# A graph network kernel: four gather slots in the splines, dense steps of the hops in a new order, copies of x and the attributes at the end of the setup

## The edit

Splines 2 and 3 gather into four slots instead of two, and GpSimd's dense addition of a block comes three blocks behind the gather instead of one. In the `hop_gather` stages the order of the due steps within a slot is another on TensorE and VectorE, and two steps move to another slot: the normalisation of y (stage 2 to 1) and the last residual (13 to 14). In the setup x and the 16 attributes are copied last, behind the loads of the first four blocks' attributes and source rows; four blocks of x are fetched there instead of ten, and the other six at the start of layer 0. Layer 0 loads attributes and source rows into four slots instead of two, and writes the permuted attributes eight blocks later.

```diff
-XRING, AHEAD = 12, 10
+XRING, AHEAD, FIRST = 12, 10, 4
+def load_rows(e, g, i):
+    r = i % RING
+    for q in range(Q):
+        e.dma_start(g["att"][32 * q:32 * q + 32, r].rearrange("p c d -> p (c d)"),
+                    g["attr3"][i * P + q * EC:i * P + q * EC + P, :].rearrange("c d -> (c d)").partition_broadcast(32)).then_inc(g["gotatt"][r], 16)
+    for q in range(Q):
+        e.dma_start(g["row"][:, r, q * P:(q + 1) * P], g["srcflat"][i * P + q * EC:i * P + q * EC + P].partition_broadcast(P)).then_inc(g["gotrow"][r], 16)
 # setup, sync
             e.wait_ge(s["flat"], 96)
+            e.wait_ge(s["tails"], 32)
+            for i in range(RING):
+                load_rows(e, g, i)
 # setup, scalar
-            e.wait_ge(s["idx"], 16 * 10)
-            e.dma_start(g["table"][0:N, :]..., a["x"]...).then_inc(g["copied"], 16)
-            e.dma_start(g["attr16"][0:E, :]..., a["attr16"]...).then_inc(s["attr"], 16)
             e.wait_ge(s["vec"], 16 * len(early))
...
-            e.wait_ge(s["attr"], 32)
+            e.wait_ge(s["shift"], 32)
+            for r in range(RING):
+                e.wait_ge(g["gotatt"][r], 64)
+                e.wait_ge(g["gotrow"][r], 64)
+            e.dma_start(g["table"][0:N, :]..., a["x"]...).then_inc(g["copied"], 16)
+            e.dma_start(g["attr16"][0:E, :]..., a["attr16"]...).then_inc(g["attrs"], 16)
 # setup, gpsimd
-            for i in range(AHEAD):
+            for i in range(FIRST):
                 fetch_x(e, g, i)
 # layer0, sync: load(i) fills slot (i + RING) % RING once block i is used
-                after(e, s["gau"], i - 1)
-                after(e, s["lo"], i - 1)
...
+                if i + RING < BLOCKS:
+                    after(e, s["gau"], i + 1)
+                    after(e, s["lo"], i + 1)
+                    load_rows(e, g, i + RING)
-            staged(e, (0, load), (0, weights))
+            staged(e, (0, weights), (0, load), (XRING - 4, kept))
 # layer0, gpsimd
+            for i in range(FIRST, AHEAD):
+                fetch(i)
 # spline
-            gx, v, lk = sb(c, "gx", [P, 2, Q, F]), sb(c, "v", [P, P]), sb(c, "lk", [P, P])
+            gx, v, lk = sb(c, "gx", [P, RING, Q, F]), sb(c, "v", [P, P]), sb(c, "lk", [P, P])
-                gather(e, s, k, i, g["ptrI"], g["runs"][0], gx, s["ex"])
+                gather_ring(e, s, i, g["ptrI"], g["runs"][0], gx, s["ex"])
-            staged(e, *([(0, sources)] if l > 1 else []), (1, dense))
+            staged(e, *([(0, sources)] if l > 1 else []), (RING - 1, dense))
-                after(e, s[f"got{k}"], 64 * j)
+                landed(e, s, i)
-                e.matmul(px[:, :], gx[:, k, :, :], ident, start=False, stop=True).then_inc(s["ex"], 1)
+                e.matmul(px[:, :], gx[:, i % RING, :, :], ident, start=False, stop=True).then_inc(s["ex"], 1)
```

More of the change, by code:

```diff
@@ L324, in setup @@
         real = sb(c, "real", [HR, 2, P])
-        p3r = g["HDW"][0:HR, 34:37].rearrange("p b w c -> p (b w c)").rearrange("p (h c) -> p h c", h=2)
+        p3r = g["HDW"][0:HR, 33:36].rearrange("p b w c -> p (b w c)").rearrange("p (h c) -> p h c", h=2)
         et = sb(c, "et", [P, ROWS])
@@ L391, in _ @@
             e.dma_start(g["attr16"][E:EP, :].rearrange("(p n) f -> p (n f)", p=120), zero[0:120, 0:80]).then_inc(s["pads"], 16)
-            e.wait_ge(s["idx"], 16 * 10)
-            e.dma_start(g["table"][0:N, :].rearrange("(p n) f -> p (n f)", p=XP), a["x"].rearrange("(p n) f -> p (n f)", p=XP)).then_inc(g["copied"], 16)
-            e.dma_start(g["attr16"][0:E, :].rearrange("(p n) f -> p (n f)", p=1000), a["attr16"].rearrange("(p n) f -> p (n f)", p=1000)).then_inc(s["attr"], 16)
             e.wait_ge(s["vec"], 16 * len(early))
@@ L398, in _ @@
             e.activation(sg, sg, ACT.Sqrt).then_inc(s["sg"], 1)
-            e.wait_ge(s["attr"], 32)
+            e.wait_ge(s["shift"], 32)
+            for r in range(RING):
+                e.wait_ge(g["gotatt"][r], 64)
+                e.wait_ge(g["gotrow"][r], 64)
+            e.dma_start(g["table"][0:N, :].rearrange("(p n) f -> p (n f)", p=XP), a["x"].rearrange("(p n) f -> p (n f)", p=XP)).then_inc(g["copied"], 16)
+            e.dma_start(g["attr16"][0:E, :].rearrange("(p n) f -> p (n f)", p=1000), a["attr16"].rearrange("(p n) f -> p (n f)", p=1000)).then_inc(g["attrs"], 16)
             e.wait_ge(s["pads"], 80)
@@ L611, in layer0 @@
     with ExitStack() as c:
-        s = sems(c, nc, "l0", "const bsame blast perm vec wcd same g hit cp pk ws base bk sent row0 row1 att0 att1 " + ln_sems("e")
+        s = sems(c, nc, "l0", "const bsame blast perm vec wcd same g hit cp pk ws base bk sent " + ln_sems("e")
                  + " xt gau g2 g3 ex m mw hi r1 mid lo sc eq cb ld0 ld ld2 ld3 addi sum av pad")
@@ L621, in layer0 @@
         x, sq, sd, h, m = (sb(c, n, [P, P]) for n in ("x", "sq", "sd", "h", "m"))
-        att = g["HDW"][:, 30:33].rearrange("p b w c -> p (b w c)").rearrange("p (k c d) -> p k c d", k=2, d=3)
         gq, gs = sb(c, "gq", [P, 3, P]), sb(c, "gs", [P, P])
         picked, found = sb(c, "picked", [P, Q, P]), sb(c, "found", [P, Q, PART])
-        row, S = sb(c, "row", [P, 2, Q * P]), sb(c, "S", [P, Q, Q * P], BF16)
+        S = sb(c, "S", [P, Q, Q * P], BF16)
         one, rest = sb(c, "one", [P, 1], BF16), sb(c, "rest", [P, 1, Q, F])
@@ L651, in weights, with kept @@
                         e.dma_start(dst, src).then_inc(s["wcd"], 16)
+            def kept(i, k, j):
+                if i == 0:
+                    e.wait_ge(g["attrs"], 16)
+                with nc.allow_non_contiguous_dma(reason="one word per feature"):
                     e.dma_start(g["attrP"].rearrange("p (q b d) -> b p q d", q=Q, d=DE)[i],
@@ L753, in squares @@
             def squares(i, k, j):
-                after(e, s[f"att{k}"], 64 * j)
+                e.wait_ge(g["gotatt"][i % RING], 64 * (i // RING + 1))
                 after(e, s["g3"], i)
@@ L757, in squares @@
                 for d in range(3):
-                    mm = e.activation(gq[:, d, :], att[:, k, :, d], ACT.Square, bias=V[f"mu{d}"], scale=V[f"sg{d}"])
+                    mm = e.activation(gq[:, d, :], g["att"][:, i % RING, :, d], ACT.Square, bias=V[f"mu{d}"], scale=V[f"sg{d}"])
                 mm.then_inc(s["gau"], 1)
@@ L823, in shared @@
                 copy(e, sc[:, :], tiles(g["srcE"], i)).then_inc(s["sc"], 1)
-                after(e, s[f"row{k}"], 64 * j)
+                e.wait_ge(g["gotrow"][i % RING], 64 * (i // RING + 1))
                 after(e, s["sc"], i + 1)
@@ L827, in shared @@
                 for q in range(Q):
-                    e.tensor_scalar(S[:, q, :], row[:, k, :], sc[:, q:q + 1], None, ALU.is_equal).then_inc(s["eq"], 1)
+                    e.tensor_scalar(S[:, q, :], g["row"][:, i % RING, :], sc[:, q:q + 1], None, ALU.is_equal).then_inc(s["eq"], 1)
                 after(e, s["hit"], Q * (i - 1))
                 for h in range(2):
-                    e.tensor_scalar(G[:, k, h, :], row[0:HR, k, :], g["tops"][:, h:h + 1], None, ALU.is_ge).then_inc(s["g"], 1)
+                    e.tensor_scalar(G[:, k, h, :], g["row"][0:HR, i % RING, :], g["tops"][:, h:h + 1], None, ALU.is_ge).then_inc(s["g"], 1)
                 for q in range(Q):
@@ L1079, in spline @@
     with ExitStack() as c:
-        s = sems(c, nc, f"sp{l}", GATHER + " yi0 yi1 yi2 yi3 yo0 yo1 ex ev lk ey hs zs t1 t4 cf tt ttc y prod red m mw "
+        s = sems(c, nc, f"sp{l}", GATHER4 + " yi0 yi1 yi2 yi3 yo0 yo1 ex ev lk ey hs zs t1 t4 cf tt ttc y prod red m mw "
                  "zh zr zv zl zy st ag")
@@ L1501, in dense_tensor @@
     s, BD = d["s"], g["BD"]
-    i = due(t, 4)
+    i = due(t, 12)
     if i is not None:
[L1504 to L1513, removed]
+        e.wait_ge(s["ga"], i + 1)
+        e.matmul(d["pab"][:, 0:NB], BD["w2aB"], d["h2"][i % 2], start=True, stop=True).then_inc(s["pb"], 1)
     i = due(t, 13)
@@ L1520, in dense_tensor @@
         e.matmul(d["po"][:, 0:NB], BD["w2bB"], d["gb"], start=False, stop=True).then_inc(s["o"], 1)
[L1521 to L1524, removed]
     i = due(t, 11)
@@ L1529, in dense_tensor @@
         e.matmul(d["pab"][:, 0:NB], BD["w2aA"], d["h2"][i % 2], start=True, stop=True).then_inc(s["pa"], 1)
+    i = due(t, 4)
+    if i is not None:
+        dense_variance(e, g, d, 1, i)
+    i = due(t, 5)
+    if i is not None:
+        after(e, s["h2"], i - 1)
+        dense_spread(e, g, d, 1, i)
+    i = due(t, 8)
+    if i is not None:
+        dense_variance(e, g, d, 2, i)
     i = due(t, 9)
@@ L1533, in dense_tensor @@
         dense_spread(e, g, d, 2, i)
+    i = due(t, 15)
+    if i is not None:
+        e.wait_ge(s["o2"], i + 1)
+        for n in range(4):
+            mm = e.transpose(d["po"][0:NP, n * P:(n + 1) * P], d["o"][:, n, :], g["ident"])
+        mm.then_inc(s["ot"], 1)
     i = due(t, 7)
@@ L1538, in dense_tensor @@
         e.matmul(d["cen2"][:, 0:NB], g["centre"], d["x"][i % 3], start=True, stop=True).then_inc(s["cen2"], 1)
[L1539 to L1542, removed]
```

(19 more changed lines are left out.)

## What the kernel has to compute

```python
edge_index = jnp.stack([src, dst])
h = jnp.maximum(_layernorm(x, axis=-1), 0.0)
x = x + _L0(h, edge_index, edge_attr_3, ...)    # segment_sum(h[dst] * gaussian(attr_3), src) @ W.T + b
h = jnp.maximum(_layernorm(x, axis=-1), 0.0)
x = x + _L1(h, edge_index, edge_attr_3, ...)    # three spline convolutions:
#   msg = sum over 8 corners of basis * (h @ W[k])[src]
#   h = batchnorm(leaky(segment_mean(msg, dst) + h @ R + b) + h)   (no leaky in the third)
h = jnp.maximum(_layernorm(x, axis=-1), 0.0)
x = x + _L2(h, edge_index)                      # three hops: h = segment_sum(norm * h[src], dst); mean of 4 states
h = jnp.maximum(_layernorm(x, axis=-1), 0.0)
x = x + _L3(h, edge_index, edge_attr_16, ...)   # edge MLP, segment mean by dst, node MLP
```

## The kernel as it stood

| what | before |
|---|---|
| median of three runs | 4745.24 us |
| profiled execution, its own time | 4746.48 us |
| its span | 4744.5 us |
| TensorE busy | 2937.2 us (62%) |
| VectorE busy | 2932.0 us (62%) |
| GpSimd busy | 2713.0 us (57%) |
| ScalarE busy | 1726.6 us (36%) |
| DMA | 284.97 MB, mean 60 GB/s |

### Profiler output for the unedited kernel

The page is one execution under the profiler, slowest core; times in us unless marked ns, Lnnn a source line. Parts: engine busy times, 40 slices in busy tenths (PEclk is TensorE's granted clock), DMA queues, the critical chain, the costliest instruction groups (busy, mean ns, idle before and its releaser), DMA issues. The chain is left out here.

```text
span 4744.5 us, 48715 instructions
## 1 busy us (share of the span) xinstructions
PE 2937.2 (62%) x12009; PEld 1788.9 (38%) x12009; DVE 2932.0 (62%) x6999; ACT 1726.6 (36%) x3915; POOL 2713.0 (57%) x2708
## 2 busy tenths in 40 slices
PE   1566553445568855777658874654877777567644
PEld 1444442222223332333333343332444444456543
DVE  2777773656579996777879986663443344455421
ACT  1555552323345523334235532321443443122211
POOL 3788866666633364545566656654453454555465
PEclk9655566666689997889989996565897888688766
DMA  7333332333322214555146633996674665322000
GB/s 182 57 51 51 49 51 56 85 92 88 94 79 79 76 35 54 59 59 63 34 64 74 78 48 41 62 63 62 71 77 56 69 77 59 27 29 27 8 10 9
DMA packets 371112, 284.97 MB, mean 60 GB/s; under 512 B 127330, under 2 KB 369924, under 8 KB 370151
## 3 DMA queue, kind: packets, MB, share of 16 engines
q0 software_dynamic: 92896, 35.52, 24.0%
q1 hardware_dynamic: 275678, 229.23, 17.1%
q10 hardware_dynamic: 2264, 17.12, 1.1%
HBM read 165.54 MB, written 132.81 MB: 63 GB/s over the span
## 5 line engine op out<-in xcount | busy, mean ns | idle before, releaser
L202 POOL DMA_INDIRECT gx<-runs,ptrI x800 | 759.0, 949 | 631.6 <-DVE hm L1882 228.6
L1161 PE MATMUL py<-Wl,TT 128*128 128x512 f32 x1200 | 631.1, 636 | 127.6 <-DVE prod L1249 118.3
L189 POOL DMA_INDIRECT gx<-runs,ptrI x400 | 380.9, 952 | 140.3 <-issue 94.1
L1249 DVE TENSOR_TENSOR prod<-py,cf 128x512 f32<-128x512 f32 x600 | 410.5, 684 | 47.0 <-issue 24.7
L1258 DVE TENSOR_REDUCE msg<-prod 128x32 f32<-128x512 f32 x600 | 410.9, 685 | 27.3
L687 POOL DMA_INDIRECT table<-av,ai x200 | 326.4, 1632 | 112.8 <-issue 55.5
L1161 PEld LDWEIGHTS py<-Wl,TT 128*128 128x128 f32 x1200 | 214.5, 202 | 403.6 <-DVE prod L1249 214.6
L174 DVE RECIPROCAL sd<-sd 128x256 f32<-128x256 f32 (+1 forms) x150 | 222.5, 1483 | 137.4 <-issue 71.5
L733 PE MATMUL ps<-MSG,G 100*128 100x257 bf16 (+2 forms) x1200 | 213.9, 361 | 105.8 <-ACT found L779 67.9
L2048 POOL DMA_INDIRECT out_x<-ot,outI x200 | 195.6, 978 | 142.1 <-ACT ot L2103 85.2
L1113 POOL TENSOR_TENSOR zv<-zv,yz 128x500 f32<-128x500 f32 x100 | 124.5, 1245 | 259.3 <-DVE zv L1240 182.3
(11 more groups left out here) (400 smaller groups left out, 7916.6 us busy)
## 6 DMA issues: line engine op xcount, KB each, us to landing
yz<-yf SPq DMA_DIRECT2D x150, 250.0 KB
yf<-zv SPq DMA_DIRECT2D x150, 250.0 KB
runs<-ag SPq DMA_DIRECT2D x300, 64.0 KB, 1.5
gx<-runs,ptrI POOLq DMA_INDIRECT x1200
row<-srcflat SPq DMA_DIRECT2D x200, 64.0 KB
xi<-xsd SPq DMA_DIRECT2D x100, 128.0 KB
table<-in_x ACTq DMA_DIRECT2D x1, 12500.0 KB, 43.9
tb<-table SPq DMA_DIRECT2D x50, 250.0 KB
```

The costliest lines, as they stand in the source:

```text
L189: e.indirect_dma_start(dst[:, k, q, :], None, src, index_column(table, i, q)).then_inc(s[f"got{k}"], 16)
L202: e.indirect_dma_start(dst[:, r, q, :], None, src, index_column(table, i, q)).then_inc(s[f"got{r}"], 16)
L1161: e.matmul(py[bank[q]][:, :], TT[:, k, q, :], Wl[:, :, :], start=True, stop=True).then_inc(s["y"], 1)
L1249: e.tensor_tensor(prod[:, q % 2], py[bank[q]][:, :].rearrange("p (f k) -> p f k", f=F), bc_first(cf[:, k, q].rearrange("p a b -> p (a b)") ...
```

## Expected

Each gain came from waiting shown by the engine setting the pace in that place (VectorE in spline 2, GpSimd in layer 0). 70 + 15 + 20 + 35 = 140 us, from 4745 to 4605 us, between 4520 and 4695.

## Measured

The kernel now needs 2.5% less time.

The changed kernel takes 4627.85 us (median of 8 runs, 4614.06 to 4649.92) where the one before took 4746.61 in the same series: the ratio is 0.9749, with a 95% interval of 0.9724 to 0.9773, about 119 us less.

What follows compares the result with a forecast made beforehand.

Steps and rivals of the forecast that it cites:

- Spline 2: Spline 2: gathers start about two blocks sooner, so VectorE's wait behind late gathers goes; 1.4 us a block, 70 us.
- Spline 3: Spline 3: no leaky step on the path to the gathers; 15 us allowed, an estimate.
- Start: Setup and layer 0: with the copies last, layer 0 begins sooner, but the first addition awaits x's copy; 20 us.
- Hops: Later hops: independent matmuls ahead and y's normalisation earlier cut TensorE's stalls; 35 of 94 us, some returning as later waits.
- The strongest way to end slower: Whole kernel: x's copy delays additions 30 us, hop chain lengthens, gathers stay late; about 4790 us; slower 0.04.
- The longer root-and-spread chain: Hops, part of the slower case: the new order lengthens this chain by half a microsecond in 100 blocks.

## Review

### Why the prediction was right, and where two of its terms were not

The forecast was 4605 us, 140 us less, in four terms; measured were 4627.85 us, 119 us less, within the range of 4520 to 4695. The main cause is the order of work on GpSimd in spline 2: the indirect gathers no longer stand behind a dense addition that itself waits for VectorE. With nothing but the addition moved to three blocks behind, the kernel took some 101 us less. The parts of the change in kernels of their own (splines 54, setup and layer 0 26, hops 19) add up to 99 us, against 119 for the whole; the interval of the first alone is 21 us to either side.

- **Spline 2: 70 us forecast, 69.6 measured in the traces, but as the sum of two effects.** The forecast read 1.4 us a block from VectorE's wait behind late gathers (49.5 us in 36 blocks), and named four slots and the later addition together as the cure. VectorE's idle time in spline 2 in fact fell by 85 us, and its busy time rose by 16. Of slots and addition, only the addition counts there. With four slots alone the kernel took 0.9991 of its time (0.9969 to 1.0012). With the addition three blocks behind and two slots it took 0.9788 (0.9738 to 0.9838), and spline 2 went from 480.7 to 378.8 us, a gain of 102 us. In the changed kernel 32 us of these are lost again, so that 69.6 are left; the forecast knew nothing of that loss, and its good number is partly luck.
- **The 32 us lost in spline 2.** With four slots GpSimd is early, and its addition starts right behind VectorE's leaky step on the dense rows, and so beside VectorE's small step lk (the leaky step on the gathered rows). lk then takes 0.96 us instead of 0.29 in nearly every block and ends 0.15 us after the addition. When the addition was made to wait for a later step of VectorE, with the four slots kept, lk was back at 0.28 us and spline 2 at 381.4 us. The Trainium skill, on the page "SBUF — State Buffer", section "Who interferes with whom", says that a VectorE instruction with two SBUF inputs contends with a GpSimd instruction that reads SBUF. In the section "Summary: rules for kernel authors" it says that in this case the second one to issue is fully blocked until the first finishes. The traces agree where VectorE comes second: with the change of the splines alone, lk, which reads v twice, ends 0.14 us after the addition in one block (2007.71 and 2007.57 us), and the product, which has one operand in PSUM, keeps its 684 ns.
- **Spline 3: 15 us forecast, 11 us lost. This step failed.** It took over the mechanism of spline 2 without a row of its own. TensorE's wait for gathers in the kernel before was 119.2 us in all, of which 100.2 fell into spline 2; the 19 us that remain are one wait, for the first block of spline 3. There was little to gain from earlier gathers, since VectorE was busy for 187.05 of 200 us. What slowed it there was the same collision as that of lk, on the step cf (products of basis factors), before (mean 722 ns) and after (721 ns) alike: with the addition behind cf, cf takes 201 ns and spline 3 353.3 us, 40 us less than in the changed kernel, of which cf alone is 26 (36.1 us busy, then 10.1). The 11 us themselves lie at the beginning: VectorE idles for 11.1 us in the 26 us behind its first product, where the timeline of the kernel before shows no idle time, while the first addition stands behind sixteen gathers instead of eight. This goes with the addition three blocks behind and not with the slots: in those 26 us VectorE is idle for 0.7 us with four slots alone, and for 4.7 with two slots and the addition three blocks behind. Through which wait it comes no run took apart.
- **Start: 20 us forecast, 24.8 measured in the trace.** With the change of setup and layer 0 alone the kernel took 0.9945 of its time (0.9929 to 0.9961), and layer 0 kept its length (612.5 us, 608.2 before). GpSimd sets its pace (in these 608 us it waited only some 28 us for others: 18.2 for earlier additions to land, 9.4 for VectorE), and only the start moved.
- **Hops: 35 us forecast, some 19 measured. This term was too large.** With the new order alone the kernel took 0.9959 of its time (0.9934 to 0.9983). TensorE's stalls of 45.6, 32.1 and 16.6 us ahead of the variances and the centring did go. But in the new order TensorE's variances come behind three other matmuls of the slot, VectorE's inverses come last in it, and the first spread moves up. With the order alone, in 650 us of the hops, ScalarE's root waits 171.2 us for the inverse (34.8 before), and TensorE waits 107.5 us for the root ahead of the spreads (101.8 with the whole change), a wait that the kernel before does not have. Which of the moved steps weighs most no run took apart. The forecast let some 60% of the 94 us come back; about 80% did.

The strongest way to end slower that the forecast named, a copy of x that delays the additions and gathers that stay late, did not occur: the first addition starts 24.8 us sooner and layer 0 takes 608.9 us (608.2 before), and spline 2 no longer shows waits for gathers behind its first block. The longer root-and-spread chain, the third part, did appear as a wait, but the kernel with the new order alone was 19 us faster and not slower.

### What to carry to other kernels

Where an engine executes in order, look for a long wait that stands in front of work that others need: moving the waiting step behind that work gave all of the splines' gain here, and deeper buffers alone gave none; they paid only in spline 3 (353.3 us instead of 371.5), after the order and the place of the addition were right. When a step is freed, look at what it now runs beside: an earlier GpSimd cost 32 us in spline 2, and a wait added in the right place gave some 80 us in the whole kernel. A mechanism seen in one stage needs its own row in the next before it gets a price there.

### What the runs showed of the hardware

A GpSimd addition of 128x500 floats (1.25 us) makes a VectorE step with both operands in SBUF that begins after it stand until it ends: lk took up to 0.96 us instead of 0.29, cf of 128x64 floats 0.90 instead of 0.20, while products and reductions beside the same additions kept some 684 ns. A VectorE step that begins first keeps its time. In spline 3 of the changed kernel the residual step (lk plus HS, both in SBUF) began 0.16 us ahead of the addition in 37 blocks and took 0.28 us; in the one block in which it began 0.19 us behind it, it took 1.20 us and ended 0.15 us after the addition, as this line of VectorE's timeline, and then one of GpSimd's, shows. In one block of spline 3 before the change the two engines began within 0.04 us of each other; there cf took 0.22 us, and it was the addition that took longer, 1.36 us instead of 1.25.

```profile
2353.17 1.20 DVE L1242 TENSOR_TENSOR lk<-lk,HS 128x128 f32<-128x128 f32 x1
```

```profile
2352.98 1.24 POOL L1131 TENSOR_TENSOR zv<-zv,yz 128x500 f32<-128x500 f32 x1 [2.82 <-ACT zv L1222]
```

Issuing indirect gathers does not do this: with two slots and the addition three blocks behind, lk took 0.29 us and cf 0.20 in rounds in which gathers were being issued at the same time, as this stretch of VectorE's timeline, and then of GpSimd's, shows.

```profile
2000.92 0.29 DVE L1220 SCALAR_TENSOR_TENSOR lk<-v 128x128 f32<-128x128 f32 x1
...
2002.31 0.20 DVE L1230 TENSOR_TENSOR cf<-basis 128x64 f32<-128x64 f32 x1
```

```profile
1999.91 1.31 POOL L189 DMA_INDIRECT gx<-runs,ptrI  x1 [1.11 <-PE px L1140]
2002.03 0.94 POOL L189 DMA_INDIRECT gx<-runs,ptrI  x1 [0.81 <-issue]
```
